# Thirty-two matmuls of ones on TensorE while the first weights are loaded

## What was changed

GpSimd sets `ones_bf` as its first memset and raises a semaphore of its own; the last memset is now that of `lift`. TensorE waits for that semaphore, and before it waits for the first weights it runs 32 bfloat16 matmuls of the 128 x 128 ones against the ones repeated to 512 columns, into one bank of `ring[1]`. Their result is read by nobody; the bank is later started afresh.

```diff
@@
 XB = 8
+WARM = 32
@@
         zeroed = sem("zeroed")
+        ones_set = sem("ones_set")
@@ tensor
+            pe.wait_ge(ones_set, 1)
+            for i in range(WARM):
+                mm(ring[1][:, 0:512].rearrange("q (h k) -> q h k", h=4), ones_bf[:, :],
+                   ones_bf[:, :].unsqueeze(1).to_broadcast([P, 4, P]), start=True, stop=True)
             pe.wait_ge(ld_w, 32)
             for i in range(4):
                 x = mm(front[0:KWIN + 1, 0:P], band[:, i, :], wpT[:, i, :], start=i == 0, stop=i == 3)
@@ gpsimd
+            gp.memset(ones_bf[:, :], 1.0).then_inc(ones_set, 1)
             for i in range(2):
                 gp.memset(vv[i][:, :, :, :], 0.0)
@@
-            gp.memset(lift[:, :], LIFT)
-            gp.memset(ones_bf[:, :], 1.0).then_inc(zeroed, 1)
+            gp.memset(lift[:, :], LIFT).then_inc(zeroed, 1)
             gp.wait_ge(zeroed, 1)
```

## The computation

```python
def reference(x, W_embed, b_embed, W_proj, b_proj, ...):
    # token embedding: width-7 convolution, 16 samples and 32 channels folded, then a projection
    h = conv(x, W_embed, pad=3) + b_embed[None, :, None]
    h = fold_16(h)                                   # (B, 512, 256)
    h = einsum('oc,bcl->bol', W_proj[:, :, 0], h) + b_proj[None, :, None]
    # attention: q, k, v = (layernorm(h) @ W_down) @ W_up, rotary part on half of q and k
    h = h + attention(layernorm(h))
    # experts: softmax router, top 512 tokens of each expert, two layers, scatter-add
    xf = layernorm(h).reshape(-1, 256)
    G, idx = top_k(softmax(xf @ router_w + router_b).T, 512)
    y = relu(xf[idx] @ w1 + b1) @ w2 + b2
    return h + zeros.at[idx].add(y * G)
```

## Baseline

| What | Value |
|---|---|
| time, median of 3 | 503.8 us |
| the profiled execution's own time | 502.65 us |
| its span in the trace | 500.8 us |
| TensorE busy | 400.7 us (80%) |
| VectorE busy | 366.7 us (73%) |
| ScalarE busy | 243.3 us (49%) |
| GpSimd busy | 211.9 us (42%) |
| first TensorE instruction starts | 10.29 us after the span's start |
| memset of `ones_bf` starts | 4.58 us after the span's start |

### Profiler output for the unedited kernel

How to read it: one execution, slowest core, us unless ns; L and a number is a source line. 1 busy time by engine, 2 the same in 40 slices (tenths; PEclk the granted TensorE clock), 3 DMA queues, 4 the chain that set the end, 5 groups by cost and what they waited for, 6 DMA issues and landing times. The chain is left out here.

```text
span 500.8 us, 10738 instructions
## 1 busy us (share of the span) xinstructions
PE 400.7 (80%) x3946; PEld 284.1 (57%) x3946; DVE 366.7 (73%) x803; ACT 243.3 (49%) x395; POOL 211.9 (42%) x160
## 2 busy tenths in 40 slices
PE   1957899999999999966533205999999999998993
PEld 1744677766667776654422102666675758475762
DVE  0675889899988988886788873686776768666641
ACT  1642556665555566531410002948566574849450
POOL 3061333443443334432970053083838365563613
PEclk9998999999999999977555555999999999999997
DMA  8931000000000000000013026063728182736303
GB/s 204 331 107 63 2 12 12 11 10 20 12 10 10 10 10 10 12 12 22 1 51 123 1 39 215 1 152 103 205 52 232 32 242 26 226 62 192 43 2 41
DMA packets 24590, 36.65 MB, mean 73 GB/s; under 512 B 2961, under 2 KB 20626, under 8 KB 23954
## 3 DMA queue, kind: packets, MB, share of 16 engines
q1 hardware_dynamic: 18290, 26.96, 16.2%
q0 software_dynamic: 6144, 8.52, 9.5%
q10 hardware_dynamic: 128, 0.79, 0.8%
HBM read 27.81 MB, written 8.45 MB: 72 GB/s over the span
## 5 line engine op out<-in xcount | busy, mean ns | idle before, releaser
L348 POOL TENSOR_TENSOR ph<-pT,ph 128x1024 f16<-128x1024 f32 x31 | 66.0, 2127 | 118.9 <-ACT pT L1133 88.4
L1272 POOL DMA_INDIRECT out<-parts,token_of x32 | 70.9, 2216 | 82.6 <-DVE parts L1055 80.2
L650 PE MATMUL ring<-kT,wh 128*128 128x512 f16 x384 | 87.0, 385 | 1.4 <-DVE kT L1039 1.4
L1230 ACT ACTIVATE xwin<-ring,b1e 128x512 f16<-128x512 f32 x64 | 44.0, 687 | 58.9 <-PE ring L650 57.6
L1044 DVE TENSOR_TENSOR xwin<-pT,xwin 128x512 f16<-128x512 f32 x64 | 44.0, 691 | 38.1 <-ACT pT L1235 38.1
L650 PEld LDWEIGHTS ring<-kT,wh 128*128 128x128 f16 x384 | 37.5, 99 | 45.4 <-issue 2.5
L1265 POOL DMA_INDIRECT got<-token_rows,token_of x32 | 35.7, 1114 | 46.0 <-issue 45.3
L1235 ACT ACTIVATE pT<-ring,b1e 128x512 f32<-128x512 f32 x64 | 43.5, 680 | 0.0
L669 PE MATMUL ring<-wh,xwin 128*128 128x256 f16 x384 | 43.2, 273 | 0.0
L669 PEld LDWEIGHTS ring<-wh,xwin 128*128 128x128 f16 x384 | 37.5, 98 | 4.4
L781 DVE TENSOR_REDUCE negmax<-ring 128x8 f32<-128x1024 f32 x32 | 39.1, 1221 | 1.2 <-PE ring L487 1.0
(11 more groups left out here) (205 smaller groups left out, 941.2 us busy)
## 6 DMA issues: line engine op xcount, KB each, us to landing
stage<-in_w SPq DMA_DIRECT2D x16, 1024.0 KB, 6.7
stage<-in_wdT SPq DMA_DIRECT2D x3, 1024.0 KB, 12.4
token_rows<-rows SPq DMA_DIRECT2D x1, 2112.0 KB, 7.9
out<-resid SPq DMA_DIRECT2D x16, 128.0 KB, 1.7
b<-in_b SPq DMA_DIRECT2D x1, 1024.0 KB, 6.2
xwin<-in_xwin ACTq DMA_DIRECT2D x2, 384.0 KB, 7.8
got<-token_rows,token_of POOLq DMA_INDIRECT x32, 3.8
out<-parts,token_of POOLq DMA_INDIRECT x32, 4.6
```

The source lines that it names most:

```text
L348: e.tensor_tensor(ph[:, 1, h, :], pT[:, h, :], ph[:, 0, h, :], ALU.subtract).then_inc(p_lo[half], 1)
L650: x = mm(o, W1[p][i][:, k, f * P:(f + 1) * P], gT[j][:, k, :], start=n == 0, stop=n == len(split_terms) - 1)
L1230: sc.activation(hid[0][:, f, :], h1, ACT.Relu, bias=bias, scale=1.0 / WSCALE).then_inc(hid_hi, 1)
L1272: gp.indirect_dma_start(out_rows, bass.IndirectOffsetOnAxis(ap=token_of[:, e, t:t + 1], axis=0), contrib[:, t, :], None, compute_op=ALU.ad ...
```

## Timing with the edit

Run time went down by 0.54%.

The changed kernel takes 501.06 us (median of 12 runs, 498.37 to 504.46) against 504.05 us (median of 12 runs, 503.11 to 505.33): a ratio of 0.9946, with a 95% interval of 0.9922 to 0.997. It is about 3 us faster, and its runs spread over 6.1 us where those of before spread over 2.2 us. The execution that was traced took 504.46 us, the slowest of its twelve, with a span of 502.7 us, so the gain cannot be read from its span; its start and its losses can be read one by one.

The account below looks back on a forecast made before the run. The prediction took TensorE at half clock to pace the start, then VectorE after eight blocks. At most 0.9 - 0.3 + 9 x 0.43 = 4.5 us could be gained; some 3 us would stay, giving 500.9 us (498.8 to 502.7).

Parts of the forecast that it names:

- The start is paced by TensorE at half clock, though the column of the granted clock says 1.00 there: Start of the kernel, after the load wait to 10.30 us: two matmuls per token block, 0.43 us each, at 1.2 GHz.
- The ones end about when the weights land: TensorE's idle wait: 32 matmuls cost about 8.9 us and end near 10.6 us, 0.3 us after the weights landed.
- the rise after 4 us: During the ones: if the clock rises after 4 us, 9 matmuls take 0.43 us each and 23 take 0.22 us.
- the 0.3 us set aside for a late folding: Before the weights are folded: the ones end 0.3 us after the weights landed, subtracted from the most to gain.
- The folding gains 0.9 us, the blocks 0.43 us each while the clock holds: Folding and convolution: folding takes about 1 us instead of 1.94, each block 0.43 us instead of 0.86.
- After eight blocks VectorE sets the pace, so at most 4.5 us can be gained: Convolution: VectorE, busy 4.32 of 5 us from 20 us on, cannot shrink; most to gain 0.9 - 0.3 + 9 x 0.43.
- The clock falls back during the convolution, since this work never raised it: Part of the way through the convolution the clock was expected to fall back, so that some 3 us stay.
- Behind the roots everything is a dependency chain, so the shift reaches the end: GpSimd's roots wait for these statistics alone until 28.80 us; the shift should pass through everything behind to the end.
- The strongest way to be slower, 508.8 us if the clock does not rise: During the ones: 32 x 0.43 = 13.7 us end at 15.4 us, 5 us after the weights; slower by over 0.2%: chance 0.05.

## Review

### Why the prediction was right

The main cause of the measured 3 us is the clock of TensorE: 32 full-width matmuls of ones, run in a wait that was idle, raise it from 1.2 to 2.4 GHz before the first weights arrive, so that the folding of the weights takes 1.07 us instead of 1.94 and the first blocks of the convolution 0.43 us instead of 0.86. With the memset moved and no matmuls the kernel took 503.4 us against 504.02, no gain; with the same 32 matmuls over 46 rows, which do not raise the clock, it took 509.01 us. The changed kernel took 501.06 us, and 500.05 us when it was run again. Three traces have the same ones at the start: the first of the changed kernel, the second from running it again, and the third with nine more matmuls of ones in two later waits.

- **The start is paced by TensorE at half clock, though the column of the granted clock says 1.00 there.** Right. A float32 matmul of the convolution took 0.43 us from start to start before and 0.22 us on the raised clock. The first change of the clock that the trace of the changed kernel shows is the fall at 14.6 us, and the pace doubled ahead of it, at 4.4 us, without a mark in the column. Ahead of the first recorded change the pace of like matmuls is the better witness. The Trainium skill, "TensorE: Matmul & The Clock Gate", Part 1 ("Seeing it yourself"), warns that the recorded events of the clock have been unreliable. This trace shows less than that: the changes that its column does show go with a change of pace (the fall at 14.6 us, the rise at 48.7), and what misleads is the 1.00 that stands ahead of the first of them.
- **The ones end about when the weights land.** Right, though the rise after 4 us, on which it rests, was an assumption: no row of the kernel before shows it. Nine slow and 23 fast matmuls were expected to start at 1.7 us and to end at 10.6. In the first trace eight slow and 24 fast ran from 0.99 us to about 9.7, TensorE waited 0.66 us more for the load, and the 0.3 us set aside for a late folding were not needed. In the second and third, ten and eleven ran slowly and the folding followed the ones without a gap, at 10.10 and 10.21 us. In the third the load had landed at about 9.9 us (issued at 1.20, 8.7 us to landing), so there most of those 0.3 us were paid.
- **The folding gains 0.9 us, the blocks 0.43 us each while the clock holds.** Right: 0.87 us, and 0.43 us. In the first trace the convolution starts 0.80 us earlier (11.81 against 12.61) and the clock falls after some six blocks; together the roots start 3.46 us earlier. In the second trace the clock fell at 15.4 us instead of 14.6, and the roots start 4.31 us earlier.
- **After eight blocks VectorE sets the pace, so at most 4.5 us can be gained.** Not reached in the first trace, and the sum was loose: it counted nine blocks where eight were named (with eight it gives 4.0 us). The fall of the clock ended the gain first, and TensorE at 0.85 us a block paced the rest. In the second trace the last block's matmul ends 4.80 us earlier than before and the roots start 4.31 us earlier, so about 0.5 us was lost behind TensorE, where VectorE was busy for 1.97 to 2.00 of every 2 us. That fits a limit of this kind and does not prove it.
- **The clock falls back during the convolution, since this work never raised it.** Right. It fell at 14.6, 15.4 and 15.7 us in the three traces, with TensorE busy without a gap since the convolution began. That such work does not raise the clock is shown: 13.7 us of back-to-back bfloat16 matmuls over 46 rows left it at half, where the same over 128 rows had raised it after eight to eleven matmuls. That the 46 rows, and not the float32 data, also let a raised clock fall is likely but was not run by itself. The Trainium skill, "TensorE: Matmul & The Clock Gate" ("What's actually happening"), says that "the default state is throttled, and activity releases the throttle". The full-width ones agree; the matmuls over 46 rows, busy without a gap for 13.7 us, do not, and here the measurement decides.
- **Behind the roots everything is a dependency chain, so the shift reaches the end.** Only in part: this is the step that was loose. The chain runs at the pace of a clock that rises at another moment in each execution. In the first trace the clock stayed at half until 48.7 us, eight transposes took 0.80 us instead of 0.44, and 1.21 of 3.46 us were left at GpSimd's first subtraction, 54 us into the kernel; in the second the clock was up from 35.9 to 39.3 us and again from 46.1, and 3.04 of 4.31 us were left. With nine more matmuls of ones in two waits at 36 and 40 us the clock stayed up, the lead grew to 5.26 us at the same place, and the kernel took 497.88 us. That the forecast of 500.9 us came within 0.2 us of the measured 501.06 is therefore in part luck: the 3 us were put down to the convolution alone, where the traces gained 3.46 and 4.31 us, and what was then lost in the attention block and in the experts had no term of its own.
- **The strongest way to be slower, 508.8 us if the clock does not rise.** It did not happen to this change, but its price was right: over 46 rows, where the clock does not rise, the kernel took 509.01 us.

The wider spread after the change (498.37 to 504.46 us in twelve runs) is explained in part. In one traced execution a wait for gathered rows of 2.18 us instead of 0.92 was followed by 24 matmuls run mostly at half clock, and 2.78 us were lost; in another execution of the same kernel the wait was 0.91 us and nothing was lost. What made that gather late, and whether such falls are more frequent than before, is not shown; six further runs of the changed kernel lay within 1.8 us (499.15 to 500.97).

### What to carry to other kernels

An idle wait of TensorE ahead of work that it paces at half clock can be filled with matmuls of constant data, provided that they raise the clock and end before the data lands. Here 32 of them over 128 rows, of which eight to eleven ran slowly, just fitted into a wait of 9.3 us; the same 32 over 46 rows made the kernel 5 us slower (509.01 against 504.02 us). Row counts between 46 and 128 were not run. This convolution over 46 rows neither raised the clock nor kept it, so the gain ended 3 to 4 us into it. Look for the next waits of the same kind: filling two more, with nine matmuls in all, took the kernel to 497.88 us in four runs, 2.2 us less than the changed kernel run beside it and 3.2 us less than in its first twelve runs. What each of the two waits is worth alone was not run.

### What was not expected of the hardware

- Being busy is not enough for the clock. Matmuls over 46 rows, 0.43 us per 512 columns and without gaps, ran 13.7 us at 1.2 GHz, and an already raised clock fell during the float32 convolution over 46 rows, at 14.6, 15.4 and 15.7 us in three executions.
- The moments of rise and fall differ between executions with the same start, and each moves what follows. The ones started at 0.99 us in three traces; their pace doubled at about 4.4, 5.2 and 5.5 us, the clock fell at 14.6, 15.4 and 15.7 us, so a later rise went with a later fall, and the roots led by 3.46, 4.31 and 4.21 us. The next rise, in the attention block, came at 48.7 us in the first and at 35.9 and 36.2 us in the others.
- The share of the granted clock stands at 1.00 until its first recorded change, even where the matmuls run at half pace (0.43 us per 512 columns before the change). Its mean over a kernel is then no measure of speed: it is 0.871 in the first trace of the changed kernel and 0.906 before, mostly because the column reads 1.00 up to 14.6 us in the one and up to 45.0 us in the other.
